# LayerNorm wholly in the prologue, a third place for decays, and moved steps in a selective-scan kernel

### What is the reference?

```python
xn = _layernorm(x)                      # x: (8, 4096, 1024)
# s = recurrent layer on xn, which normalises once more:
xn2 = (xn - mu) * rsqrt(var + 1e-5) * ln_gamma + ln_beta
u, z = jnp.split(xn2 @ in_proj_w, 2, axis=-1)          # 2048 channels each
u = silu(causal_depthwise_conv4(u) + conv_b)
Bm = (u @ x_proj_w)[..., 16:]
delta = softplus(u @ dt_proj_w + dt_proj_b)
A = -jnp.exp(A_log)                                    # (2048, 16)
# scan over time, 16 states a channel:
h = h * exp(delta_t * A) + (u_t * delta_t) * B_t
y = sum of h over the 16 states
y = (y + u * D_param) * silu(z)
s = y @ out_proj_w + xn
g = silu(tanh(xn @ weight @ aux_weight1 @ aux_weight2 + bias))
out = x + s * g
```

### What does the change do?

All 32 layernorm tiles are made in the prologue: with item i of chunk 0 go the tiles of `made(i)`, one or two, 12 with every 7 items. The tiles in chunk 1, and their statistics on VectorE and activations on ScalarE, are gone. The y banks `yps` hold the decay of step 3 of every slot, ahead of that slot's y sums, which begin at step 7 instead of 6; the decay waits for the gate of the slot before. The other 15 decays of a slot alternate between the two old places. The silu block of ScalarE moves from step 17 or 16 (step 1 or 0 of the next slot) to step 20 or 19 (step 4 or 3), the gate from step 19, 16, 17, 19 in chunks 0 to 3 to step 16, 16, 16, 17, and most projections by one or two steps. z is held in float32 until its silu, and the silu of z for chunk 0 goes to `szr`. z of item 0 is projected in the prologue. At the end of a chunk, u and convolution of the last item go into the second-last slot, the convolution is copied to `sp` ahead of its silu. The diff, cut to its core:

```diff
-LNN = (1, 3, 5, 7, 9, 11, 12, 13)
-LNT = (2, 4, 6, 8, 10, 12, 13, 14)
-NPRE = NT - len(LNT)
-LAG, Y0 = 1, 6
+SY = 3
+LAG, Y0 = 1, 7
 STEP = {
-    "d": (2, 3), "rl": (4, 5), "ex": (5, 6), "ln": (6, 7), "dd": (7, 8),
-    "e": (8, 9), "eo": (9, 10), "T": (2,), "To": (3, 4), "Tn": (4,),
-    "u": (10, 11), "uo": (11, 12), "z": (12, 13), "zo": (13, 14),
-    "v": (14, 15), "vs": (17,), "es": (17,), "zs": (17,),
-    "m": (8, 9), "mo": (9, 10), "x": (7,), "xo": (9,), "g": (17,), "st": (3,), "rt": (9,), "sh": (8,), "no": (9, 10),
+    "d": (4, 5), "rl": (6, 7), "ex": (7, 8), "ln": (8, 9), "dd": (9, 10),
+    "e": (10, 11), "eo": (11, 12), "m": (10, 11), "mo": (11, 12),
+    "u": (12, 13), "uo": (13, 14), "z": (14, 15), "zo": (15, 16),
+    "v": (16, 17), "vs": (20,), "es": (20,), "zs": (20,),
+    "x": (7,), "xo": (9,), "g": (16,),
+}
+NEXT = {
+    "z": (4, 5), "zo": (5, 6), "e": (5, 6), "eo": (6, 7), "d": (6, 7),
+    "rl": (7, 9), "ex": (8, 10), "ln": (9, 11), "dd": (10, 12),
+    "u": (11, 12), "uo": (12, 13), "v": (13, 13), "vo": (14, 14),
+    "vs": (17,), "es": (17,), "zs": (17,),
 }
 LAST = {
-    "u": (1, 1), "uo": (2, 2), "v": (3, 3), "vs": (5,), "x": (6,), "xo": (8,),
-    "d": (8, 8), "rl": (10, 11), "ex": (11, 12), "ln": (12, 13),
-    "dd": (13, 14), "e": (15, 16), "eo": (16, 17), "m": (15, 16), "mo": (16, 17),
-    "z": (17, 18), "zo": (18, 19), "zs": (33,),
+    "u": (-2, -1), "uo": (-1, -1), "v": (-1, 0), "vs": (1,),
+    "x": (3,), "xo": (5,), "d": (6, 7), "rl": (8, 9), "ex": (9, 10),
+    "ln": (10, 11), "dd": (11, 12), "e": (12, 13), "eo": (13, 14),
+    "m": (12, 13), "mo": (13, 14),
 }
 MORE = [
-    {"g": (19,)},
-    {"dd": (7, 9), "g": (16,), "sh": (7,), "d": (2, 4), "vs": (16,),
-     "es": (16,), "zs": (16,), "T": (1,)},
-    {"ex": (6, 7), "v": (15, 15)},
-    {"g": (19,), "rl": (4, 6), "ln": (7, 8)}]
+    {"vs": (19,), "es": (19,), "zs": (19,), "uo": (13, 15)},
+    {"rl": (6, 8), "dd": (8, 9), "u": (11, 12)},
+    {"vs": (19,), "es": (19,), "zs": (19,)},
+    {"g": (17,), "dd": (7, 10), "d": (4, 4)}]
+MNEXT = [
+    {"d": (6, 6), "rl": (7, 8), "ex": (8, 9), "ln": (9, 10),
+     "dd": (10, 11)},
+    {"rl": (6, 9), "g": (17,)},
+    {"dd": (9, 11)}]
 MLAST = [
-    {"g": (18,), "xo": (7,), "zs": (32,)},
-    {"d": (9, 9), "rl": (11, 12), "ex": (12, 13), "ln": (13, 14),
-     "dd": (14, 15), "xo": (9,)},
-    {"dd": (12, 13), "ln": (13, 13)}]
+    {"z": (12, 14), "zo": (13, 15), "d": (5, 6), "eo": (14, 14),
+     "rl": (9, 10)},
+    {},
+    {"v": (0, 1), "xo": (4,), "ex": (8, 10), "x": (4,), "zs": (21,)}]
 OJ = {1: 2, 2: 2, 3: 1, 4: 2, 5: 1, 6: 2, 7: 2, 8: 1, 9: 2, 10: 1, 11: 2,
       12: 2, 13: 1, 14: 2, 15: 1}
-OF, OS = (6, 13), (10, 17)
-OT, OV, OG = (11, 17), ((13, 14), (17, 19)), (21, 27)
+OF, OS = (9, 13), (11, 18)
+OT, OV, OG = (12, 17), ((13, 14), (17, 19)), (21, 23)
 
 
 def at(q, key):
 
-    c, j = divmod(q, NJ)
+    c, j = divmod(max(q, 0), NJ)
     if c < NCH - 1 and j == NJ - 1:
         return MLAST[c].get(key) or LAST.get(key) or STEP[key]
+    if c < NCH - 1 and j == NJ - 2:
+        return MNEXT[c].get(key) or NEXT.get(key) or STEP[key]
     return MORE[c].get(key) or STEP[key]
...
     if key in ("e", "eo", "es"):
-        return 0 <= q < NJ
+        return (-1 if key == "es" else 0) <= q < NJ - 1
     if key in ("m", "mo"):
         return q // NJ == 2
+    if key == "vo":
+        return 0 <= q < NQ - NJ and q % NJ == NJ - 2
     if key in ("x", "xo"):
         return 0 <= q < NQ - NJ and q % NJ == NJ - 1
-    if key in ("T", "To", "Tn"):
-        return q // NJ == 1 and q % NJ in LNT
-    if key in ("st", "rt", "sh", "no"):
-        return q // NJ == 1 and q % NJ in LNN
     if key == "g":
...
 def due(q, s, key, p=0):
 
-    return [r for r in (q - 2, q - 1, q)
+    return [r for r in (q - 2, q - 1, q, q + 1)
             if has(r, key) and (q - r) * S + s == at(r, key)[p]]
+
+
+def two_back(m):
+
+    q, s = divmod(m, S)
+    n = q * (S - 1) + (s if s < SY else s - 1) - 2
+    q, s = divmod(n, S - 1)
+    return q * S + (s if s < SY else s + 1)
+
+
+def parity(m):
+
+    q, s = divmod(m, S)
+    return (q * (S - 1) + (s if s < SY else s - 1)) % 2
...
+def made(i):
+
+    if not 0 <= i < NJ:
+        return range(0)
+    return range(min(NT, TT + 12 * i // 7), min(NT, TT + 12 * (i + 1) // 7))
...
+        def decays(m):
+            return yps if m % S == SY else dab[parity(m)]
...
+        zf = zr[:, 0:2, :].rearrange("p a t -> p (a t)").bitcast(F32)
+        zo = zr[:, 2, :]
+        xst = [ze[:, 0, :], ze[:, 1, :], yb[:], szr[:]]
+        zef = ze.rearrange("p a t -> p (a t)").bitcast(F32)
...
             for i in range(NJ):
                 u_out(i)
-                n = TT + i
-                if i:
-                    norm(n - 1, x_buf(n - 1))
+                for n in made(i - 1)[0:1]:
+                    norm(n, xs[n % 4])
                 if i + 2 < NJ:
                     cast(i + 2)
-                x_in(h, n)
-                stats(n, x_buf(n))
-                spread(n)
+                for n in made(i)[0:1]:
+                    h.wait_ge(d_x[n % 4], 16 * ((n - TT) // 4 + 1))
+                    stats(n, xs[n % 4])
+                    spread(n)
+                for n in made(i - 1)[1:2]:
+                    norm(n, xs[n % 4])
+                for n in made(i)[1:2]:
+                    h.wait_ge(d_x[n % 4], 16 * ((n - TT) // 4 + 1))
+                    stats(n, xs[n % 4])
+                    spread(n)
...
-                h.tensor_tensor(yb[:], yps, ze[:, q % 2, :] if q < NJ else
-                                szr[:], ALU.mult).then_inc(v_yb, 1)
+                h.tensor_tensor(yb[:], yps, szr[:], ALU.mult).then_inc(v_yb, 1)
...
                     h.tensor_tensor_scan(
-                        hb[:, m % 8, :], dab[m % 2], pbf[
+                        hb[:, m % 8, :], decays(m), pbf[
                             :, m // 2 % 3, s % 2, :],
                         0.0 if c == 0 else hst[:, j, s:s + 1],
                         ALU.mult, ALU.add).then_inc(v_h, 1)
                     for r in due(q, s, "g"):
                         gate(r)
-                    for r in due(q, s, "st"):
-                        n = ln_next(r)
-                        x_in(h, n)
-                        stats(n, x_buf(n))
-                        spread(n)
-                    for r in due(q, s, "sh"):
-                        shift(ln_next(r))
...
             def z_copy(i, p):
-                k = i - NJ
                 filled(h, p, "z", i)
-                if k >= 3 and p == 0:
-                    h.wait_ge(d_szs[k % 3], 16 * (k // 3))
+                if i == NJ:
+                    for n in range(NT - 3, NT):
+                        xn_kept(h, n)
                 elif p == 0:
-                    h.wait_ge(d_xns[k], 16 * (NPRE // 3))
-                h.activation(zr[:, k % 3, p * HT:(p + 1) * HT], main[p],
+                    h.wait_ge(a_zs, i - NJ)
+                h.activation(zf[:, p * HT:(p + 1) * HT], main[p],
                              AF.Copy).then_inc(e_b[p], 1)
 
             def ze_copy(q, p):
                 filled(h, p, "z", q)
-                if q >= 2:
-                    h.wait_ge(v_yb, q - 1)
-                else:
-                    h.wait_ge(d_xhs[q], 16 * TT // 2)
-                h.activation(ze[:, q % 2, p * HT:(p + 1) * HT], main[p],
-                             AF.Copy).then_inc(e_b[p], 1)
+                if q == 0:
+                    for k in range(4):
+                        h.wait_ge(d_xhs[k], 16 * TT // 2)
+                elif p == 0:
+                    h.wait_ge(a_ze, q)
+                h.activation(zef[:, p * HT:(p + 1) * HT], place(p, "z", q),
+                             AF.Copy).then_inc(group(p, "z", q)[1], 1)
 
             def ze_silu(q):
                 for p in range(2):
                     read_out(h, p, "z", q)
-                h.activation(ze[:, q % 2, :], ze[:, q % 2, :],
-                             AF.Silu).then_inc(a_ze, 1)
+                if q:
+                    h.wait_ge(v_yb, q)
+                h.activation(szr[:], zef, AF.Silu).then_inc(a_ze, 1)
 
             def z_silu(i):
-                k = i - NJ
                 for p in range(2):
                     read_out(h, p, "z", i)
-                h.activation(zr[:, k % 3, :], zr[:, k % 3, :],
-                             AF.Silu).then_inc(a_zs, 1)
+                if i > NJ:
+                    h.wait_ge(d_szs, 16 * (i - NJ))
+                h.activation(zo, zf, AF.Silu).then_inc(a_zs, 1)
...
+                if c and j == NJ - 2:
+                    for p in range(2):
+                        read_out(h, p, "v", i)
+                    h.activation(uc[:, c % 2, j, :], sp.rearrange(
+                        "p a t -> p (a t)"), AF.Silu, bias=prmv(P_CB + j)
+                        ).then_inc(a_v, 1)
+                    return
...
+            def v_copy(i, p):
+                filled(h, p, "v", i)
```

(149 more changed lines are left out.)

79 lines of the change are left out of this document (13 added, 66 removed).

### Where does the old version spend its time?

How to read it: one execution, slowest core, us unless ns; L and a number is a source line. 1 busy time by engine, 2 the same in 40 slices (tenths; PEclk the granted TensorE clock), 3 DMA queues, 4 the chain that set the end, 5 groups by cost and what they waited for, 6 DMA issues and landing times.

```text
span 3146.8 us, 37531 instructions; the slowest of 8 cores (3131.7 to 3146.8 us)
## 1 busy us (share of the span) xinstructions
PE 2387.7 (76%) x10048; PEld 940.6 (30%) x10048; DVE 2634.0 (84%) x1576; ACT 2085.8 (66%) x2706; POOL 2443.5 (78%) x844
## 2 busy tenths in 40 slices
PE   5978787778776676766677777777767888778779
PEld 3433232223222222222222223332223333333324
DVE  5648988888878988888888999999989888998951
ACT  5557777777767767667766777777766666666641
POOL 5768888888867877777768888888878888888842
PEclk9988888898888777877888999999989989899889
DMA  8872222332142222222123122221152223222223
GB/s 225 208 232 60 51 61 67 74 74 54 41 148 78 66 61 81 74 54 81 55 97 105 60 67 67 94 67 61 57 188 91 89 76 101 88 91 84 84 94 131
DMA packets 159411, 286.07 MB, mean 91 GB/s; under 512 B 77599, under 2 KB 80031, under 8 KB 157864
## 3 DMA queue, kind: packets, MB, share of 16 engines
q1 hardware_dynamic: 155752, 260.61, 25.9%
q0 software_dynamic: 3456, 23.07, 4.8%
HBM read 235.26 MB, written 92.41 MB: 104 GB/s over the span
## 4 chain that ended last, share of the span: by engine, by line
DVE 34%; PE 22%; issue 21%; ACT 16%; DMA 2%; POOL 2%; DVEq 1%; ACTq 0%; SPq 0%; POOLq 0%
DVE hb L863 30%; PE psf L1202 7%; ACT psf L1064 6%; PE psf L1271 3%; ACT L1064 3%; PE psf L1257 3%; PE psf L1315 2%; PE psf L1293 2%; PE psf L1221 2%; POOL pbf L1500 2%; PE psf L1304 2%; ACT uc L992 1%; DVE yb L840 1%; ACT zr L980 1%; DVE dl L827 1%
## 5 line engine op out<-in xcount | busy, mean ns | idle before, releaser
L1500 POOL TENSOR_TENSOR pbf<-wu,brep 128x2048 bf16<-128x2048 bf16 x512 | 2076.1, 4063 | 490.4 <-DVE hb L863 471.8
L863 DVE TENSOR_TENSOR_SCAN hb<-psf,hst,pbf 128x1024 bf16<-128x1024 f32 x768 | 1751.9, 2333 | 214.5 <-ACT psf L1064 192.7
L1064 ACT ACTIVATE psf<-dl,aneg 128x1024 f32<-128x1024 f32 x1024 | 1135.7, 1113 | 523.9 <-DVE hb L863 514.2
L1271 PE MATMUL psf<-hb,idb 128*128 128x512 bf16 x2048 | 634.3, 419 | 460.5 <-DVE hb L863 431.1
L863 DVE TENSOR_TENSOR_SCAN hb<-psf,pbf 128x1024 bf16<-128x1024 f32 x256 | 569.9, 2274 | 93.0 <-ACT psf L1064 81.8
L1257 PE MATMUL psf<-uc,wdt 128*128 128x512 bf16 x2032 | 496.8, 406 | 156.1 <-ACT lnx L915 82.8
L1271 PEld LDWEIGHTS psf<-hb,idb 128*128 128x128 bf16 x2048 | 165.2, 99 | 857.7 <-issue 759.3
L1202 PE MATMUL psf<-xh,win 128*128 128x512 bf16 x1536 | 383.9, 396 | 3.9 <-ACT uc L992 3.9
L1257 PEld LDWEIGHTS psf<-uc,wdt 128*128 128x128 bf16 x2032 | 205.9, 103 | 441.0 <-issue 243.9
L1221 PE MATMUL psf<-upre,cdg 128*128 128x512 bf16 x1024 | 236.7, 379 | 4.9 <-ACT upre L943 4.3
L1315 PE MATMUL psf<-uc,win 128*128 128x512 bf16 x1024 | 233.1, 381 | 8.9 <-ACT lnx L1093 5.6
(11 more groups left out here) (99 smaller groups left out, 1806.7 us busy)
## 6 DMA issues: line engine op xcount, KB each, us to landing
wdt<-wdt_sp SPq DMA_DIRECT2D x64, 512.0 KB, 4.0
lnx<-x_tm SPq DMA_DIRECT2D x48, 512.0 KB, 3.8
win<-win_sp SPq DMA_DIRECT2D x48, 512.0 KB, 4.1
brep<-b_sp SPq DMA_DIRECT2D x32, 512.0 KB, 7.4
yb_sp<-yb SPq DMA_DIRECT2D x64, 256.0 KB, 3.6
win<-yb_sp SPq DMA_DIRECT2D x32, 512.0 KB, 4.6
out_tm<-lnx SPq DMA_DIRECT2D x32, 512.0 KB, 2.6
cdg<-cd_sp SPq DMA_DIRECT2D x48, 256.0 KB, 4.2
```

Of the source, the lines that this page charges most:

```text
L863: h.tensor_tensor_scan(hb[:, m % 8, :], dab[m % 2], pbf[:, m // 2 % 3, s % 2, :], 0.0 if c == 0 else hst[:, j, s:s + 1], ALU.mult, ALU.add ...
L1064: h.activation(dab[m % 2], dl[:, q % 2, :], AF.Exp, scale=aneg[:, q % NJ, s:s + 1]).then_inc(a_da, 1)
L1271: x = h.matmul(yps[:, p * HT:(p + 1) * HT], idb[:], hb[:, m % 8, p * HT:(p + 1) * HT], start=(s == 0), stop=False)
L1500: h.tensor_tensor(pbf[:, m // 2 % 3], wu[:, q % 2, None, :].broadcast_to([128, 2, TS]), brep[:, 2 * k:2 * k + 2, :], ALU.mult).then_inc(g_ ...
```

### How long did it take before?

| what | value |
|---|---|
| time, median of 3 runs | 3158.19 us (3153.3 to 3262.67) |
| time of the profiled execution | 3148.61 us |
| span of its slowest core | 3146.8 us (cores 3131.7 to 3146.8) |
| VectorE busy | 2634.0 us, 84% |
| GpSimd busy | 2443.5 us, 78% |
| TensorE busy (matmuls) | 2387.7 us, 76% |
| ScalarE busy | 2085.8 us, 66% |
| decays, L1064 | 1024 of 1113 ns |
| scans, L863 | 768 of 2333 ns and 256 of 2274 ns |
| chain that ended last | VectorE 34%, TensorE 22%, issue 21%, ScalarE 16% |

### Faster or slower?

The edit saved 3.3% of the run time.

The change took 3036.63 us (median of four runs, 3033.53 to 3057.43) beside 3153.44 us for the kernel before, a ratio of 0.9637 (95% interval 0.9581 to 0.9692), in a second measurement on one chip with one of the experiments. The first measurement gave 0.9671 (0.9579 to 0.9763); in three of its six runs, and in three of six with layernorm alone, one die had a lower granted clock, so there the runs without this and the cores of the other die are read (the first measurement's plain median is 3117.57 us, and its profile is read on core 6, span 3020.0 us).

A forecast was written before the change was run, and what follows sets the result against it. VectorE was taken to set the pace (1024 scans of about 2.3 us), waiting mostly for ScalarE's decays. Chunk gains of 52, 90, 25 and 5 us sum to 172, less 28 for the prologue: net 144, from 3158 to 3014 us, range 2980 to 3065.

The forecast's parts named there:

- That ScalarE's decays are what VectorE waits for, and that layernorm in chunk 1 is paid for in such waits: Chunk 1: VectorE waits 95.7 us on ScalarE and spends some 17 us on eight tiles' statistics; 90 us taken back.
- That these waits come from the ScalarE activations and VectorE statistics that a layernorm tile adds: Chunk 1: layernorm tiles add ScalarE activations and VectorE statistics, and one gap reaches 5.67 us.
- That silus moved behind a third ready decay leave a shorter gap: Silus go behind step 4's decay, when decays 2, 3 and 4 can stand ready: three scans or 6.8 us.
- The size of that gap in chunk 0: Chunk 0, from scan 2's start: 1.1 us for decay 4, about 7.0 for block and decay 5; gap about 1.3 us.
- Chunk 0's term: Chunk 0 saves 2.8 us a slot and part of the smaller gaps, about 52 us.
- Chunk 2's term: Chunk 2: of VectorE's 41.7 us of waits for ScalarE's decays, 25 us are taken back.
- Chunk 3's term: Chunk 3 has no such silus and its tanh stays near where it was: 5 of 53.2 us gained.
- The prologue's term: Prologue: 12 tiles per 7 items instead of 7, all three engines near full, z of item 0 ahead; costs 28 us.
- The strongest way to a slower result: TensorE's lateness reaches scans through gate and y sums: 1.5 us in 64 slots, ending near 3218 us; over 2% slower 0.03.

The follow-up runs named there:

- one of the experiments: Against the kernel before: layernorm all in the prologue, two decay places, gate at step 17 in chunks 0 and 3, other steps as before; 3082.45 us, ratio 0.9761.

### Why was the prediction right, and where it was wrong?

Forecast was 3014 us, with 2980 to 3065 as the range; the change took 3036.6 us beside 3153.4. The direction and the range hold. The gain was 117 us where 144 were forecast, and three of the sum's terms were well off: those of chunks 0, 2 and 3. Chunks 0 and 2 gave 51 us less than forecast and chunks 1 and 3 gave 20 us more; that the sum came out no further off is in part luck.

Terms: a slot is one group of channels in one chunk. It has 16 steps, and in each ScalarE makes a decay and VectorE runs a scan over it. The gate is VectorE's multiply of y with silu(z) at a slot's end, which lies at a step of the next slot; the silu block is ScalarE's silus for a slot, between two table loads. A decay place is the buffer in which a decay waits for its scan.

The main cause. VectorE, which scans for about 2.3 us and waits for ScalarE's next decay, waits less, and most of that is in chunk 1, which fell from 746.9 to 646.2 us, its waits for decays from 97.8 to about 22 us. Three parts of the change did it. Layernorm moved to the prologue, with nothing else changed, took chunk 1 to 676.5 us (-70.4), cost some 28 us ahead of the first scan, and made the kernel 3110.8 us beside 3151.1 (ratio 0.9874), a net 40 us. With the gate at an earlier step as well it took 3082.5 us, 28 less. The rest, the moved silus and projections together with the third place for decays, brought it to 3036.6 us, 46 less and the largest part net.

- That ScalarE's decays are what VectorE waits for, and that layernorm in chunk 1 is paid for in such waits: right. The forecast was 90 us for the chunk and the measurement 100.7.
- That these waits come from the ScalarE activations and VectorE statistics that a layernorm tile adds: only in part. In eight slots of chunk 1 the scan of step 5 waited about 5.6 us, 41 of the chunk's 97.8 us, and there ScalarE itself stood idle. TensorE could not begin the projection of delta before ScalarE had copied out the tile's transposes, and ScalarE, in order, then waited for that projection ahead of the next decay. TensorE waited 82.8 us in this way in the chunk. With layernorm moved alone these gaps are gone. From the kernel before, first TensorE, then ScalarE at one of them, ahead of VectorE's gap of 5.67 us:

```profile
1289.11 8.62 PE L1257 MATMUL psf<-uc,wdt 128*128 128x512 bf16 x32 [10.36 <-ACT lnx L915]
...
1294.43 0.69 ACT L1017 ACTIVATE sp<-psf,dtc 128x512 f32<-128x512 f32 x1 [4.55 <-PE psf L1257]
```

- That silus moved behind a third ready decay leave a shorter gap: right, and it needs both halves. The moved steps with two places took 3129.9 us, slower than layernorm alone, with gaps of 4.06 us in chunk 0 and 3.06 us in chunk 2; with the third place they are 1.86 and 0.80 us. The third place with the silus at their old steps gave nothing: 3080.3 us, the same as the 3082.5 us with two places and the gate at the same step. In chunk 1 the silus' gaps fell from 27.0 to 8.6 us in all. Gaps of about 1.1 us at step 12, 17.7 us in all with layernorm alone, are gone there too; they are also gone in the kernel with the moved steps and two places, so they belong to the steps and not to the third place.
- The size of that gap in chunk 0 (forecast 1.3 us, measured 1.86): the forecast put the block behind the decay of step 4. In chunks 0 and 2 it lies behind that of step 3. Counted from the start of decay 2, two decays (2.23 us), a table load (1.28), the silus, a second load and decay 4 take about 9.1 us, and the scans of steps 1 to 3 end 7.6 us after that start.
- Chunk 0's term, 52 us, measured 24.5: mis-sized. The silus' gap fell by 2.25 us in each of 15 slots, 34 us in all, but the second one of 0.89 us is there as before, 0.96 us two steps later, gaps ahead of the slots' first scans (5 us in all) are new, and near the chunk's end the scans wait 9.5 us for the y sums. The chunk's last two slots gained nothing either: 97.4 us before, 97.2 after.
- Chunk 2's term, 25 us, measured 1.5: wrong. The silus' gap did fall, from 1.94 to 0.80 us (30.0 to 11.3 us in all), but the projections moved from step 8 to 10 as well, and where the copies of their results had left gaps of about 0.2 us, they now leave 0.85 to 1.21 us in a slot at steps 12 and 13. A slot stayed at 41 us, and the chunk's waits for decays, 41.7 us, are still 41.3. ScalarE, in order, waits for TensorE's result ahead of the next decay. VectorE's timeline in chunk 2 after the change, both gaps of one slot:

```profile
1886.18 13.56 DVE L856 TENSOR_TENSOR_SCAN hb<-psf,hst,pbf 128x1024 bf16<-128x1024 f32 x6 [0.80 <-ACT psf L1073]
...
1906.75 11.66 DVE L856 TENSOR_TENSOR_SCAN hb<-psf,hst,pbf 128x1024 bf16<-128x1024 f32 x5 [1.21 <-ACT psf L1073]
```

and ScalarE's at the second, where the step 12 decay comes behind a copy that waited for a matmul:

```profile
1904.41 0.60 ACT L1087 ACTIVATE lnx<-psf 128x512 bf16<-128x512 f32 x1 [3.46 <-PE psf L1286]
1904.90 1.11 ACT L1073 ACTIVATE psf<-dl,aneg 128x1024 f32<-128x1024 f32 x1
1907.33 0.60 ACT L1087 ACTIVATE lnx<-psf 128x512 bf16<-128x512 f32 x1 [1.31 <-PE psf L1286]
```

- Chunk 3's term, 5 us, measured 14.7, and a part of chunk 0's: the forecast left out the gate's step. The gate (1.20 us) moved in these chunks from behind a wait of VectorE to ahead of it: in chunk 0 the wait for the decay behind the silus, in chunk 3 the wait for TensorE's output tile (13.6 us in all, then 3.6). That alone took chunk 0 from 691 to 675 us and chunk 3 from 711 to 702. In chunk 0 of the full change the gate still comes early, but the wait lies three scans behind it, so the silus' gap gains one scan (2.25 us) against the kernel before, and no gate on top.
- The prologue's term, 28 us, measured 26.4: the size was right, which is luck, and its reason wrong. The forecast had TensorE, VectorE and ScalarE near full. On core 6 they are at 87, 65 and 70%; the DMA engines are at 91% (83 to 88% on the cores of the second measurement), and VectorE waits for x tiles (14.6 us in two groups) and for stores. What sets the prologue's length was not tested by a run.
- The strongest way to a slower result, TensorE's lateness reaching the scans through the gate and the y sums, is real and small: the scans wait 9.5 us for the y sums in chunk 0 where they had not before; in chunk 1 it is 2.6 us (4.0 before), in chunk 2 none (2.7 before). The larger way from TensorE to the scans is the one of chunk 2, through ScalarE's copies.

The new chunk ends (u and convolution of the last item a slot earlier) show no gain in the traces: the last two slots of chunks 1 and 2 took 93.0 and 90.7 us with layernorm moved alone, and 92.2 and 91.8 after the full change. They were not undone by themselves in a run, nor were z in float32 and the early z of item 0, so what each of these is worth within the 46 us stays open.

The Trainium skill, in "ScalarE: Activation LUTs", section "What ACT_TABLE_LOAD costs", gives 1283 ns for a load and another 1380 ns of drain, 2.66 us for every switch of tables. The trace agrees on the load, 1.28 us, and shows no such drain here: the load starts 0.02 us after the decay before it and the silu 0.02 us after the load. By the page's figure the two switches of the block would make the gap in chunk 0 some 2.8 us longer than the 1.86 us measured, an estimate from that page; the measurement decides.

### What carries over to other kernels?

Where two engines feed each other through a few buffers, a block of other work on the producer costs the consumer what is longer than the buffered work, so put it where most buffers stand filled, and put the consumer's own side work right ahead of the remaining wait: here a 1.1 us instruction moved by two steps in two of four chunks took 25 us off them, and one more buffer was worth nothing until the block moved behind it. A sum of waits is not a sum of gains: ask which step each gap belongs to, and which other work takes its place when the steps move. The same side work can have two prices: a layernorm tile cost 8.8 us in chunk 1, 5.1 of them in one wait that went from ScalarE to TensorE and back, and about 3.5 us in the prologue. So read a wait on: the engine that is waited for may itself be waiting.

### What was not expected of the hardware?

TensorE's granted clock, given here as a chunk's mean over its two levels (2.4 GHz, which is 1, and 1.2 GHz, which is 0.5), differed by stage. Chunk 1 had 0.79 before, 0.80 with layernorm gone, 0.83 to 0.84 with the moved steps and two places, and 0.86 after the full change, while chunk 2 went from 0.91 to 0.88; chunk 0 had 0.87 before and 0.84 to 0.87 after, by core. The matmuls of chunk 1 are almost the same with layernorm gone and in the full change, so their spacing differs; what in it moves the clock no run separates. A small rise bought little: with the third place and the silus at the old steps chunk 1 had 0.83 and took 675.3 us, with two places and the same gate 0.80 and 676.6 us. What the rise to 0.86 gave is not shown. The lower clock in chunk 2 did not make that chunk longer than before. From the full change, core 6, chunks 1 and 2 in the windows view:

```profile
904.10:1550.30 646.20, 479.83 (x1857) 189.22 (x1858) 617.74 (x306) 464.64 (x594) 559.89 (x158) 0.86 0.27 75
1550.30:2212.60 662.30, 537.88 (x2113) 209.31 (x2110) 620.05 (x305) 479.23 (x627) 552.77 (x145) 0.88 0.24 77
```
